# Two-expert feed-forward: both experts on every token, or rows sorted into bins of one expert each

**Trace summary.** The page is one execution under the profiler, slowest core; times in us unless marked ns, Lnnn a source line. Parts: engine busy times, 40 slices in busy tenths (PEclk is TensorE's granted clock), DMA queues, the critical chain, the costliest instruction groups (busy, mean ns, idle before and its releaser), DMA issues. The chain is left out here.

```text
span 735.7 us, 14969 instructions
## 1 busy us (share of the span) xinstructions
PE 723.3 (98%) x5760; PEld 607.3 (83%) x5760; DVE 384.0 (52%) x1004; ACT 405.2 (55%) x1430; POOL 111.2 (15%) x154
## 2 busy tenths in 40 slices
PE   8999999999999999999999999999999999999997
PEld 6785778877998998877878888888989777889886
DVE  2748566466345355444674565445263755653341
ACT  3554566358376265765574476484546555645551
POOL 2312011001102013120120002021032300000220
PEclk9999999999999999999999999999999999999999
DMA  7960000300000040312000300000210003000000
GB/s 266 418 273 1 1 2 1 114 2 2 5 16 9 5 137 2 119 65 73 1 2 1 115 1 2 5 22 6 73 66 1 1 2 115 1 2 8 1 2 14
DMA packets 11972, 35.92 MB, mean 49 GB/s; under 512 B 3584, under 2 KB 7808, under 8 KB 8704
## 3 DMA queue, kind: packets, MB, share of 16 engines
q1 hardware_dynamic: 10368, 33.06, 12.3%
q10 hardware_dynamic: 1152, 0.87, 0.4%
q0 software_dynamic: 384, 1.05, 0.4%
HBM read 33.93 MB, written 1.05 MB: 48 GB/s over the span
## 5 line engine op out<-in xcount | busy, mean ns | idle before, releaser
L915 ACT ACTIVATE probs<-scores,minus_max 128x128 f32<-128x128 f32 x520 | 183.5, 377 | 85.0 <-DVE minus_max L1021 84.2
L915 ACT ACTIVATION_READ_ACCUMULATOR probs<-scores,minus_max 128x1 f32 x520 | 112.3, 216 | 0.0
L1021 DVE TENSOR_REDUCE minus_max<-scores 128x4 f32<-128x512 f32 (+1 forms) x136 | 87.2, 659 | 41.6 <-PE scores L654 15.1
L575 POOL TENSOR_TENSOR rstd<-var_eps,minus_half 128x1 f32<-128x1 f32 x64 | 35.3, 552 | 441.7 <-DVE var_eps L977 441.7
L582 POOL TENSOR_TENSOR probs<-probs,inv_total 128x512 f32<-128x512 f32 x64 | 66.5, 1047 | 137.3 <-DVE inv_total L1028 137.0
L689 PE MATMUL attended<-table,probs 128*128 128x128 f32 x520 | 75.3, 275 | 0.1
L435 ACT ACTIVATE probsT<-attended 128x512 f32<-128x512 f32 (+1 forms) x87 | 49.7, 583 | 42.4 <-PE attended L689 42.0
L689 PEld LDWEIGHTS attended<-table,probs 128*128 128x128 f32 x520 | 59.6, 141 | 14.1 <-issue 9.8
L795 PEld LDWEIGHTS products<-xnT,w_ff 128*128 128x128 f32 x512 | 59.4, 192 | 3.9 <-issue 3.4
L795 PE MATMUL products<-xnT,w_ff 128*128 128x128 f32 x512 | 61.3, 276 | 0.9 <-DVE xnT L438 0.9
L855 PE MATMUL products<-w_ff,keys 128*128 128x256 f32 x256 | 58.3, 382 | 0.3 <-ACT keys L940 0.3
(11 more groups left out here) (159 smaller groups left out, 1269.0 us busy)
## 6 DMA issues: line engine op xcount, KB each, us to landing
w_ff<-in_one SPq DMA_DIRECT2D x8, 1024.0 KB, 4.9
w_ff<-in_three SPq DMA_DIRECT2D x8, 1024.0 KB, 4.8
w_mlp_gate<-in_mlp_gate SPq DMA_DIRECT2D x1, 1408.0 KB, 18.9
w_mlp_up<-in_mlp_up SPq DMA_DIRECT2D x1, 1408.0 KB, 19.3
w_down<-in_down SPq DMA_DIRECT2D x1, 1280.0 KB, 19.7
w_one_kv<-in_one_kv SPq DMA_DIRECT2D x1, 1024.0 KB, 7.8
w_one_q<-in_one_q SPq DMA_DIRECT2D x1, 1024.0 KB, 8.9
w_one_o<-in_one_o SPq DMA_DIRECT2D x1, 1024.0 KB, 9.9
```

The source lines that it names most:

```text
L575: nc.gpsimd.tensor_tensor(rstd[:, n:n + 1], var_eps[:, n:n + 1], minus_half[:], ALU.pow).then_inc(s_rstd, 1)
L915: last = nc.scalar.activation(probs[n % RING][:, j, :], scores.bank(key)[:, j * P:(j + 1) * P], ACT.Exp, bias=minus_max[:, b, h + j:h + j ...
L1021: nc.vector.tensor_reduce(minus_max[:, b, h:h + g], scores.bank(key)[:, 0:g * P].rearrange("p (h k) -> p h k", h=g), AX.X, ALU.max, negate ...
```

**Timings so far.**

- median time of 3 runs: 738.57 us
- profiled execution, its time: 737.56 us
- its span: 735.7 us
- TensorE matmul busy: 723.3 us (98%)
- TensorE weight load busy (overlaps): 607.3 us (83%)
- VectorE busy: 384.0 us (52%)
- ScalarE busy: 405.2 us (55%)
- GpSimd busy: 111.2 us (15%)
- granted TensorE clock: 1.00
- HBM read, written: 33.93 MB, 1.05 MB

**Task.**

```python
vm = expert_mask(token_type_ids)[..., None]      # type of this token and of the next are both 1
...
hidden_states = hidden_states + cctx @ cdense_w
mi = rms_norm(hidden_states, ln_post_attn_w)
v_out = jax.nn.silu(mi @ v_gate) * (mi @ v_up) @ v_down      # 256 -> 688 -> 256
l_out = jax.nn.silu(mi @ l_gate) * (mi @ l_up) @ l_down
hidden_states = hidden_states + jnp.where(vm, v_out, l_out)
```

**Patch.** The batches form two teams, 0 to 4 and 5 to 7. A step "plan" counts the tokens of the first expert with small matmuls and gives every token of a team a row number: tokens of the first expert from row 0 on, the others from the end. After "cross", GpSimd scatters the 128 rows of a batch by an indirect DMA into a DRAM buffer, `rows_in`, of the team, which has one more block of 128 rows than the team has batches. A bin is one such block, and all its rows belong to one expert; there are ten. A step "rows" loads a bin, and the norm, gate, up and down products run on it with the weights of its expert, which are loaded per bin into one of two buffers; the number of the expert is read from a register for six of the bins. The result goes to `rows_out` in DRAM, and a step "gather" reads each batch's rows back by an indirect DMA ahead of "three". Blocks "one" and "three" now share the buffers of all their weights, and the list ORDER is a new one.

```diff
+TEAMS = ((0, 1, 2, 3, 4), (5, 6, 7))
+BINS = [(g, j) for g, team in enumerate(TEAMS) for j in (0, len(team), *range(1, len(team)))]
+BUFFERS = 3
...
         @block_.sync
...
+            def expert_of(n):
+
+                if n in EXPERT:
+                    return slice(EXPERT[n], EXPERT[n] + 1)
+                sp.wait_ge(s_place, 2)
+                return bass.ds(sp.value_load(which[0:1, n:n + 1], min_val=0, max_val=1), 1)
...
+                if kind == "rows":
+
+                    g, j = BINS[q]
+                    m = q % BUFFERS
+                    if q >= BUFFERS:
+                        sp.wait_ge(s_rows_out[q - BUFFERS], 16)
+                    for p in TEAMS[g]:
+                        sp.wait_ge(s_scattered[p], 16)
+                    sp.dma_start(bin_x[m][:], rows_in[g][j * P:(j + 1) * P, :]).then_inc(s_rows[m], 16)
+                if kind == "gu" and i == 2 and q + 2 < len(BINS):
+                    products.wait_full(sp, key)
+                    load_expert_gu(q + 2, expert_of(q + 2))
+                if kind == "down":
+                    if q + 2 < len(BINS):
                         products.wait_full(sp, key)
+                        load_expert_down(q + 2, expert_of(q + 2))
+                    products.wait_emptied(sp, key)
+                    g, j = BINS[q]
+                    sp.dma_start(rows_out[g][j * P:(j + 1) * P, :], bin_x[q % BUFFERS][:]).then_inc(s_rows_out[q], 16)
...
         @block_.gpsimd
...
+                    if kind == "gather":
+
+                        for n_bin, (g, j) in enumerate(BINS):
+                            if g == TEAM[q]:
+                                pool.wait_ge(s_rows_out[n_bin], 16)
+                        if q < SLOTS:
+                            pool.wait_ge(s_scattered[BATCH + q - SLOTS], 16)
+                        else:
+                            pool.wait_ge(s_stored[s], 16 * (q // SLOTS))
+                        pool.indirect_dma_start(x[s][:], None, rows_out[TEAM[q]],
+                                                bass.IndirectOffsetOnAxis(ap=row_of[:, q:q + 1], axis=0)).then_inc(s_gathered[q], 16)
...
+                if (kind, block) == ("wo", "cross"):
+
+                    pool.wait_ge(s_place, 2)
+                    pool.wait_ge(s_zeroed, 16 * len(TEAMS))
+                    products.wait_emptied(pool, (kind, block, q, 0))
+                    pool.indirect_dma_start(rows_in[TEAM[q]], bass.IndirectOffsetOnAxis(ap=row_of[:, q:q + 1], axis=0),
+                                            x[s][:], None).then_inc(s_scattered[q], 16)
...
         @block_.tensor
...
                 elif kind == "gu":
 
-                    have("two_mlp")
+                    pe.wait_ge(s_expert_gu[q % 2], 16 * (q // 2 + 1))
                     key, bank = fill(kind, block, q, i)
                     copied(("nT", block, q, 0))
-                    n = min(2, FC - 2 * i)
-                    for g, name in enumerate(("mlp_gate", "mlp_up")):
-                        for j in range(n):
-                            t = 2 * i + j
-                            for c in range(DC):
-                                last = mm(bank[:, (2 * g + j) * P:(2 * g + j + 1) * P], w[name][:, c, t * P:(t + 1) * P],
-                                          xnT[s][:, c, 0, :], start=(c == 0), stop=(c == DC - 1))
+                    for j in range(min(4, GU - 4 * i)):
+                        t = 4 * i + j
+                        for c in range(DC):
+                            last = mm(bank[:, j * P:(j + 1) * P], expert_gu[q % 2][:, c, t * P:(t + 1) * P], bin_xnT[s][:, c, :],
+                                      start=(c == 0), stop=(c == DC - 1))
                     products.filled(last, key)
 
                 elif kind == "down":
+                    pe.wait_ge(s_expert_down[q % 2], 16 * (q // 2 + 1))
                     key, bank = fill(kind, block, q, 0)
-                    copied(*[("gu", block, q, j) for j in range(-(-FC // 2))])
-
-                    mm(bank[:], gated_up(s, 0, 1), w["down_rest"][:], start=True, stop=False)
-                    for t in range(2 * FFULL):
-                        e = t // FFULL
-                        last = mm(bank[:, e * D:(e + 1) * D], gated_up(s, 1 + t, 1), w["down"][:, t, :],
-                                  start=False, stop=(t == 2 * FFULL - 1))
+                    copied(*[("gu", block, q, j) for j in range(3)])
+                    for t in range(DOWN):
+                        last = mm(bank[:, 0:D], bin_hidden[s][:, t * P:(t + 1) * P], expert_down[q % 2][:, t, :],
+                                  start=(t == 0), stop=(t == DOWN - 1))
                     products.filled(last, key)
...
         @block_.vector
...
+                elif kind == "rows":
+                    dve.wait_ge(s_rows[s], 16 * (q // BUFFERS + 1))
+
+                elif kind == "gather":
+                    dve.wait_ge(s_gathered[q], 16)
```

More of the change, by code:

```diff
@@ L31 @@
 NORMS = 16
+TEAMS = ((0, 1, 2, 3, 4), (5, 6, 7))
+BINS = [(g, j) for g, team in enumerate(TEAMS) for j in (0, len(team), *range(1, len(team)))]
+BUFFERS = 3
+EXPERT = {n: 0 if j == 0 else 1 for n, (g, j) in enumerate(BINS) if j in (0, len(TEAMS[g]))}
+TEAM = {q: g for g, team in enumerate(TEAMS) for q in team}
 HEAD = {"one": 64, "self": 16, "cross": 8, "three": 64}
@@ L40 @@
 STATISTICS = {("gate", None): "fuse", ("xn", "fuse"): "one", ("wo", "one"): "one_ff", ("ff2", "one"): "self",
-              ("wo", "self"): "cross", ("wo", "cross"): "mlp", ("down", "mlp"): "three", ("wo", "three"): "three_ff"}
+              ("wo", "self"): "cross", ("rows", "mlp"): "mlp", ("gather", "three"): "three", ("wo", "three"): "three_ff"}
 CENTRED = ("one", "one_ff", "three", "three_ff")
@@ L46, with slot @@
 WIDE = ("one", "three")
+def slot(block, q):
+    if block == "mlp":
+        return q % BUFFERS
+    return (BATCH + q if block in ("three", "three_ff") else q) % SLOTS
 ORDER = """
-mem:00 mem:10 scores.fuse:00 soft.fuse:00 mem:20 turn.fuse:00s scores.fuse:10 soft.fuse:10 values.fuse:00
-scores.fuse:20 turn.fuse:10s mcT:00 values.fuse:10 soft.fuse:20 gate:00 kv.one:12v xn.fuse:00 turn.fuse:20s kv.one:22s
-xn.one:00 values.fuse:20 kv.one:10s mcT:10 kv.one:00s gate:10 nT.one:00s kv.one:03v q.one:00s kv.one:02s xn.fuse:10
@@ L52 @@
[L52 to L56, removed]
@@ L67 @@
[L67 to L71, removed]
@@ L77 @@
[L77 to L91, removed]
@@ L97 @@
[L97 to L101, removed]
@@ new lines @@
+gate:00 turn.fuse:20s xn.fuse:00 mcT:10 kv.one:02s values.fuse:20 xn.one:00 gate:10 kv.one:22s kv.one:23s kv.one:12s
+nT.one:00s kv.one:21s kv.one:01s q.one:00s mcT:20 plan:00 scores.one:00 soft.one:01 soft.one:00 xn.fuse:10 q.one:01v
+inv.one:01 xn.one:10 gate:20 kv.one:20s nT.one:10s scores.one:01 soft.one:03 turn.one:01v inv.one:00 soft.one:02
+xn.fuse:20 inv.one:03 q.one:10s inv.one:02 xn.one:20 q.one:11s turn.one:00v scores.one:10 nT.one:20v turn.one:03v
+turn.one:02v soft.one:10 q.one:21v values.one:01s values.one:00s inv.one:10 scores.one:11 soft.one:11 soft.one:12
@@ new lines @@
+values.self:20 turn.fuse:30v soft.cross:11 kv.one:31s values.fuse:30 scores.cross:11 mcT:30 soft.cross:13
+soft.cross:12 turn.cross:10v wo.self:20 turn.cross:11s inv.cross:10 turn.cross:13s xn.cross:20 gate:30 turn.cross:12s
+kv.one:33s nT.cross:20v rT.cross:10s values.cross:10 kv.one:30s xn.fuse:30 wo.cross:10 mem:40 kv.one:32s xn.one:30
+cq.cross:20s scores.fuse:40 soft.fuse:40 nT.one:30s scores.cross:20 turn.fuse:40v soft.cross:20 soft.cross:21
+kv.one:40s values.fuse:40 q.one:30s mcT:40 scores.cross:21 soft.cross:23 soft.cross:22 turn.cross:20v turn.cross:21v
@@ new lines @@
+ckv.cross:21 inv.cross:20 gate:40 kv.one:42s turn.cross:22s turn.cross:23s rT.cross:20v scores.one:30 soft.one:30
+xn.fuse:40 values.cross:20 soft.one:31 q.one:31v wo.cross:20 xn.one:40 mem:50 inv.one:30 kv.one:51v nT.one:40s
+scores.fuse:50 scores.one:31 soft.fuse:50 inv.one:31 turn.fuse:50v soft.one:32 turn.one:30v soft.one:33 q.one:40v
+values.fuse:50 q.one:41v inv.one:32 turn.one:31v scores.one:40 mcT:50 soft.one:40 inv.one:33 kv.one:43v gate:50
+turn.one:32s turn.one:33s kv.one:50s inv.one:40 scores.one:41 values.one:30s xn.fuse:50 values.one:31v kv.one:41s
@@ new lines @@
+ckv.cross:50 kv.one:62s turn.self:50s scores.cross:40 soft.self:53 soft.cross:40 values.fuse:60 turn.self:52s
+kv.one:60s mcT:60 inv.self:50 turn.self:53v soft.cross:41 rT.self:50v scores.cross:41 soft.cross:42 values.self:50
+soft.cross:43 turn.cross:40s ckv.cross:51 wo.self:50 turn.cross:41s xn.cross:50 inv.cross:40 gate:60 turn.cross:43s
+turn.cross:42s kv.one:61s nT.cross:50s rT.cross:40s values.cross:40 cq.cross:50s xn.fuse:60 wo.cross:40 mem:70
+scores.cross:50 scores.fuse:70 xn.one:60 soft.cross:51 soft.fuse:70 soft.cross:50 nT.one:60v kv.one:70s kv.one:71v
@@ new lines @@
+q.one:60v turn.fuse:70s turn.cross:51s scores.cross:51 soft.cross:52 rows.mlp:00 soft.cross:53 values.fuse:70
```

(185 more changed lines are left out.)

339 lines of the change are left out of this document (156 added, 183 removed).

**After the run.** Faster: a run takes 4.5% less time than it did.

The changed kernel takes 705.4 us (median of 4 runs, 704.89 to 706.64) against 738.36 us (median of 4 runs) for the kernel before: a ratio of 0.9553, 95% interval 0.9541 to 0.9565, faster by 33.0 us. The profiled execution of the changed kernel took 706.64 us, with a span of 704.9 us.

The account below looks back on a forecast made before the run. TensorE was taken to bound the kernel, busy 723.3 of 735.7 us; 52 us less TensorE work gave 686.6 us with unchanged idle time, and 10 us of new waits led to 697 us, range 683 to 720.

Parts of the forecast that it names:

- the work saved: Expert products on TensorE: gate and up 35.5 us less, down 17.7 us less, net 52 us less TensorE.
- the new waits: Rows through DRAM, expert weights reloaded per bin, VectorE's in-order stops, team-end barriers: 10 us of TensorE idle.
- its additions: Extra TensorE work: four transposes for two more bins and some ten narrow matmuls of the plan, together about 1.5 us.
- the stop itself: VectorE stops in order at 10 row loads and 8 gathers; counted within the 10 us of TensorE idle.
- counter-case: All 18 VectorE stops hold TensorE for a full 4.5 us: 81 us come back, about 768 us; slower given 0.05.

**Why the prediction was right, and where its terms were off.**

**The main cause.** The kernel became 33.0 us faster because TensorE, which bounds it, multiplies each row with one expert's weights instead of two: 880 matmul records of the expert products became 560, and TensorE's busy time fell from 723.3 to 683.2 us. That this work sets the time was shown by putting more than that back: in the changed kernel with two of its row loads issued sooner (told below), every expert product of the bins was computed twice, and the span grew by 75.0 us, all of it TensorE busy time. The forecast of 697 us in 683 to 720 named this cause; 705.4 us were measured. Both of its terms were too hopeful, the work saved by some 8 us and the new waits by some 2 to 4 us.

**The term that was mis-sized: the TensorE work saved, 52 us by the forecast, about 44 us by the runs.** The forecast divided the busy time of a group by its records: 94.7 us / 704 = 0.1345 us for 128 columns, 0.2325 us for 256. But these busy times overlap between groups. Before, all TensorE groups by shape add up to 822.1 us, while the engine was busy for 723.3 us; one record of 128 columns lasts 276 ns, but the next starts after less than half of that, so each short run of records counts an end that runs beside the next group's start. A long run has one such end. The chain that ended last in the changed kernel lists such runs from start to start:

```profile
540.58 5.36 PE products L960 x48
...
617.57 3.57 PE products L886 x32
622.22 3.46 PE products L949 x16
```

That is 5.36 / 48 = 0.1117 us for 128 columns and 3.46 / 16 = 0.216 us for 256. With these prices, and twice the 256-column price as an estimate for 512, the work of the expert products before is 704 x 0.1117 + 160 x 0.216 + 16 x 0.432 = 120.1 us, and after 440 x 0.1117 + 120 x 0.216 = 75.1 us: 45.0 us saved, where the busy times of the groups say 59.9 and the forecast 53.2, or 52 net of its additions (the plan and four more transposes, some 1 us). The run with every expert product computed twice confirms the price: 75.1 us expected by it, 75.0 measured in the span. With the two long stops removed, the kernel took 693.64 us, 45.0 below the kernel before on the same chip (738.65 us). TensorE's busy time as a whole is a less steady measure: it fell by 40.1 us with the stops, when some matmuls ran at half clock, and by 46.4 us without them; but in the first 20 us alone, where these two kernels run the same steps, it was 16.5 us in the one profile and 13.9 us in the other. (The Trainium skill, "Perfetto Trace Analysis", section "Identifying the Most-Contended Engine", says that matmul busy time is not a good measure of how close a kernel is to its roofline, because matmuls are pipelined. No run here tests that; 822.1 against 723.3 us is another trap of overlapping matmuls, in sums over groups.)

**The term that came near by a guess: 10 us for new waits.** The forecast gave 10 us of TensorE idle time, without a sum, for ten row loads and eight gathers at which VectorE stops, the barriers of the teams, the way through DRAM and the weight reloads. TensorE's idle time did rise by 9.3 us. But the new waits cost some 13 us of span (about 44 us of work saved, 30.8 us of span gained), and nearly all of it, 13.7 us by the profiled spans and 11.8 us by the medians, came from one thing that the forecast did not name: the place of two of the ten row loads in the queue. It had named the stop itself, VectorE waiting in order for row loads, but not what would make it long. So the size came near by luck. Twice SyncE issued the 128 KB of rows of a bin 0.5 us behind 1.4 MB of expert weights on the same queue. They landed after 7.0 and 5.6 us instead of 2.6, VectorE stopped at them in order, and TensorE stood for 6.2 and 2.8 us. Within the first stop, and just after the second, the clock also fell to half (granted clock 0.50), and the matmuls that came next ran slowly: 16 of them took 3.58 us instead of 2.02. With those two loads issued just ahead of the weights, and nothing else changed, the span fell from 704.9 to 691.2 us and the median from 705.4 to 693.6 us, and the clock stayed full. With the two loads issued some 16 and 6 us earlier still, it took 694.2 us, no better: only the place behind the weights mattered. (The Trainium skill, "DMA: Bandwidth & Descriptors", section "Queues, rings and completion order", says that each DMA engine consumes the descriptors of a ring in order; the 7.0 us behind the weights and the read of the rows 2.7 us after issue ahead of them agree.)

**What was feared and did not happen.** The forecast's counter-case, 18 stops of VectorE of 4.5 us each that all reach TensorE, would have given 768 us. VectorE did wait, five times for bins (14.8 us) and five times for gathers (11.3 us), but only the two waits for bins told above held TensorE for more than 1.0 us. Of the others, the longest wait for a gather, 4.4 us, came through as 1.0 us, and the last wait for a bin, 2.6 us, as 0.6 us. Reloading 2.2 MB per bin cost some 2 us at most: with these loads left out and the waits kept, the span was 689.6 us in the one run, against 691.2 us for the kernel with the rows ahead of the weights. And with every expert product of the bins computed twice, the kernel took 30.1 us more than the kernel before on its chip (768.81 against 738.72 us), where the expert products alone, at the prices above, give 2 x 75.1 - 120.1 = 30.1 us. So with the two loads in the right order, all else that the change brought costs next to nothing on balance.

**What less TensorE work alone gave.** With half of the expert products left out of the kernel before, in its old list of steps and with no rows moved, TensorE lost some 60 us of work by the prices above, but the kernel took 703.0 us, 35.6 below the kernel before (738.65 us on the same chip). TensorE's idle time rose from 12.4 to 29.4 us. So of 60 us of work left out, 35.6 us came off in the old list; the changed kernel, with its two loads in the right order, has only 14.3 us of idle time. That its new list of steps makes the difference is likely, as ScalarE and VectorE are about as busy in both (396 and 383 us; 404 and 383 us with the products left out), but it is not shown: no run has the new list without the moved rows.

**What to carry to other kernels.**

Price saved TensorE work by the distance from start to start in long runs, not by a group's busy time over its records; here the second said 53 to 60 us where 45 were to be had. On a queue that carries both bulk weights and small transfers that an engine stops for in order, issue the small ones first: two loads in the wrong order took back 12 of 45 us. When the bounding engine's work is cut, see whether the others still keep up in the same order of steps.

**What the runs showed of the hardware.**

Short stops cost more than their length. Windows of the changed kernel around its two stops (granted clock is the third number from the end):

```profile
338.00:340.80 2.80, 0.14 (x2) 0.00 (x0) 0.00 (x0) 0.00 (x0) 0.00 (x0) 1.00 0.73 227
340.90:347.50 6.60, 3.13 (x15) 3.16 (x16) 4.56 (x13) 3.39 (x17) 2.63 (x3) 0.50 0.24 95
...
423.00:425.50 2.50, 0.00 (x0) 0.00 (x0) 2.43 (x10) 0.00 (x0) 0.59 (x1) 1.00 0.74 292
426.30:429.40 3.10, 3.10 (x9) 2.33 (x8) 0.32 (x1) 2.01 (x11) 0.00 (x0) 0.50 0.04 13
```

The clock fell to half, 1.2 GHz, within the first stop, some 2.7 us after the last matmul, and in the second after TensorE had already resumed from 2.8 us without a matmul. Sixteen records of 128 columns right behind the first stop took 3.58 us, against 2.02 us at full clock in the kernel without the stop.

An indirect DMA of 128 rows of 1 KB landed in 2.5 us (scatter) and 2.8 us (gather), by the medians, 0.4 and 0.7 us more than the 2.1 us of a plain store of the same size (`out<-x`) by the same engine.
